# q, k and v from float32 operands, and filling matmuls of float16 with 512 columns

**Profile.** The page is one execution under the profiler, slowest core; times in us unless marked ns, Lnnn a source line. Parts: engine busy times, 40 slices in busy tenths (PEclk is TensorE's granted clock), DMA queues, the critical chain, the costliest instruction groups (busy, mean ns, idle before and its releaser), DMA issues.

```text
span 129.1 us, 3005 instructions; the slowest of 8 cores (127.6 to 129.1 us)
## 1 busy us (share of the span) xinstructions
PE 111.2 (86%) x944; PEld 84.2 (65%) x944; DVE 78.3 (61%) x183; ACT 74.8 (58%) x130; POOL 53.6 (42%) x78
## 2 busy tenths in 40 slices
PE   2998937879899999979999799765999989999980
PEld 2985725676685666622446544354989979899970
DVE  2464999698939897877796956635326652600032
ACT  4001680457767797875796897746752575535520
POOL 6420387413602249899401945200260642524420
PEclk9999999999999999995999999999999999999999
DMA  0998496700897230000000000000000000020002
GB/s 4 196 228 246 112 349 182 144 0 8 246 312 220 58 129 5 5 0 3 5 0 3 3 5 0 0 0 0 8 0 0 3 5 0 0 91 5 0 0 91
DMA packets 5372, 8.59 MB, mean 67 GB/s; under 512 B 1215, under 2 KB 3563, under 8 KB 5358
## 3 DMA queue, kind: packets, MB, share of 16 engines
q1 hardware_dynamic: 5356, 8.41, 23.2%
q10 hardware_dynamic: 2, 0.01, 0.0%
HBM read 7.79 MB, written 0.59 MB: 65 GB/s over the span
## 4 chain that ended last, share of the span: by engine, by line
PE 47%; DVE 25%; issue 11%; DMA 5%; ACT 3%; SPq 3%; POOL 2%; DVEq 1%; POOLq 0%; ACTq 0%
PE ps_b L427 6%; DMA wq_raw_c<-in_L_cond_b_qkv 5%; PE ps_a L292 5%; PE ps_d L483 3%; DVE neg_max L1010 3%; PE ps_d L553 2%; DVE t_lo L929 2%; PE ps_d L560 2%; DVE wide L900 2%; DVE stats L886 2%; PE ps_d L554 2%; PE ps_c L532 2%; PE ps_c L531 2%; PE ps_c L536 2%; POOL rstd L1169 2%
## 5 line engine op out<-in xcount | busy, mean ns | idle before, releaser
L1010 DVE TENSOR_REDUCE neg_max<-ps_b 128x2 f32<-128x512 f32 x32 | 21.1, 684 | 3.8 <-PE ps_b L427 3.6
L1192 POOL TENSOR_TENSOR g_lo<-squares,g_hi 128x256 fp32r<-128x256 f32 x17 | 12.8, 756 | 22.5 <-ACT g_hi L787 22.2
L1195 POOL TENSOR_TENSOR w_lo<-w_raw,w_hi 128x288 fp32r<-128x288 f32 (+1 forms) x15 | 13.0, 896 | 9.6 <-ACT w_hi L756 9.3
L292 PE MATMUL ps_b<-ident 128*128 128x128 f32 x68 | 10.9, 328 | 2.4 <-POOL ident L1202 2.4
L427 PE MATMUL ps_b<-kT,qT 54*128 54x256 f16 x64 | 11.7, 284 | 0.8 <-DVE neg_max L1010 0.6
L292 PEld LDWEIGHTS ps_b<-ident 128*128 128x128 f32 x68 | 10.2, 238 | 2.6 <-issue 2.4
L763 ACT ACTIVATE probs<-ps_c,score_scale 128x1024 f32<-128x1024 f32 x8 | 8.9, 1108 | 2.2 <-PE ps_c L465 2.1
L763 ACT ACTIVATE probs<-ps_a,score_scale 128x1024 f32<-128x1024 f32 x8 | 8.9, 1109 | 0.9 <-PE ps_a L465 0.8
L427 PEld LDWEIGHTS ps_b<-kT,qT 54*128 54x128 f16 x64 | 4.0, 97 | 7.7 <-issue 6.5
L292 PE MATMUL ps_a<-ident 128*128 128x128 f32 x52 | 8.9, 297 | 0.0
L781 ACT ACTIVATE squares<-ps_c,b_cols 128x256 f32<-128x256 f32 x9 | 4.3, 474 | 7.5 <-PE ps_c L537 7.5
(11 more groups left out here) (242 smaller groups left out, 314.2 us busy)
## 6 DMA issues: line engine op xcount, KB each, us to landing
w_raw<-in_L_cond_w SPq DMA_DIRECT2D x1, 1296.0 KB, 10.3
wm<-in_L_cond_w_mod SPq DMA_DIRECT2D x1, 1152.0 KB, 6.1
w_raw<-in_L_cond_w SPq DMA_DIRECT2D x1, 1152.0 KB, 5.9
wq_raw<-in_L_cond_w_qkv SPq DMA_DIRECT2D x3, 288.0 KB, 7.2
res<-in_x SPq DMA_DIRECT2D x2, 288.0 KB, 3.5
wm<-in_L_cond_w_mod SPq DMA_DIRECT2D x1, 576.0 KB
gates<-gates_scratch SPq DMA_DIRECT2D x2, 288.0 KB, 3.5
out_x<-gated SPq DMA_DIRECT2D x4, 144.0 KB, 1.8
```

The costliest lines, as they stand in the source:

```text
L292: pe.matmul(dst[:, 0:P], ident[:, :], ident[:, :], start=True, stop=True)
L1010: dve.tensor_reduce(neg_max[s][:, quad // 2, qt, parity, j:j + 2], ps_max[:, BANK * parity:BANK * (parity + 1)].rearrange("p (j n) -> p j ...
L1192: pool.tensor_tensor(g_lo[s][:, m, :], g_full[:, n % G_BUFS, :], g_hi[s][:, m, :].bitcast(F32), ALU.subtract).then_inc(g_lo_kept, 1)
L1195: pool.tensor_tensor(lo, raw, hi.bitcast(F32), ALU.subtract).then_inc(done, 1)
```

**Starting point.**

| what | before |
|---|---|
| time, median of 3 runs | 131.86 us (131.53 to 132.58) |
| the profiled execution's own time | 130.81 us |
| its span on the slowest core (127.6 to 129.1 over the cores) | 129.1 us |
| TensorE matmuls (PE) busy | 111.2 us, 86% |
| TensorE weight loads (PEld) busy | 84.2 us, 65% |
| VectorE (DVE) busy | 78.3 us, 61% |
| ScalarE (ACT) busy | 74.8 us, 58% |
| GpSimd (POOL) busy | 53.6 us, 42% |
| chain that ended last, by engine | PE 47%, DVE 25%, issue 11%, DMA 5%, ACT 3% |

**Task.**

```python
def _ln(z, scale=None):
    m = jnp.mean(z, axis=-1, keepdims=True)
    v = jnp.mean(jnp.square(z - m), axis=-1, keepdims=True)
    y = (z - m) * jax.lax.rsqrt(v + EPS)
    return y if scale is None else y * scale

mod = jax.nn.swish(c) @ w_mod + b_mod
sh_msa, sc_msa, g_msa, sh_mlp, sc_mlp, g_mlp = jnp.split(mod, 6, axis=1)
xn = _ln(x) * (1 + sc_msa[:, None, :]) + sh_msa[:, None, :]
qkv = xn @ w_qkv + b_qkv
q, k, v = qkv.reshape(B, N, 3, NH, HD).transpose(2, 0, 3, 1, 4)
q = _ln(q, g_q)
k = _ln(k, g_k)
attn = softmax(einsum('bhqd,bhkd->bhqk', q, k) * HD ** (-0.5))
o = einsum('bhqk,bhkd->bhqd', attn, v)
x = x + g_msa[:, None, :] * (o.reshape(B, N, H) @ w_proj + b_proj)
xn2 = _ln(x) * (1 + sc_mlp[:, None, :]) + sh_mlp[:, None, :]
x = x + g_mlp[:, None, :] * (gelu(xn2 @ w1 + b1) @ w2 + b2)
```

**Patch.** For q/k/v, the split into rounded part and remainder goes: TensorE multiplies the float32 tiles `t_full` and `wq_raw` directly, first v (144 columns, which need no centring), then q and k (288 columns each). The last rows keep their split. `t_full` exists once for each sequence; for sequence 0, ScalarE writes its second tile of channels from another bank of PSUM (`TURNED_AT`). `wq_hi`, `wq_lo` and all that wrote them go. The warming matmuls ahead of q/k/v of sequence 0 are 4 instead of 10, and the 8 ahead of sequence 1's modulation go. Between the maxima of sequence 0, `fill` takes the place of `keep_warm`: a float16 identity against 512 columns. The loads of `g_q` and `g_k` are issued earlier, and some VectorE steps change places.

```diff
+                def fill(count, dst):
+                    for _ in range(count):
+                        pe.matmul(dst, ident16[:, :], ident16[:, None, :].broadcast_to([P, BANK // P, P]), start=True, stop=True)
...
-                def qkv_hi(s, t):
-                    if t == 0:
-                        pe.wait_ge(xt_hi_kept, s + 1)
-                        pe.wait_ge(wv_hi_done, 2)
-                        if s > 0:
-                            pe.wait_ge(v_kept, 1)
+                def qkv_v(s, ts):
+                    if s == 0:
+                        pe.wait_ge(wv_in, 16)
+                    else:
+                        pe.wait_ge(xc_full_kept, 2)
+                        pe.wait_ge(v_kept, 1)
+                    for k in range(2):
+                        if s == 0 and k == 1:
+                            pe.wait_ge(xt_full_kept_act, 1)
+                        else:
+                            pe.wait_ge(xt_full_kept, 1 if s == 0 else 2 + k)
+                        for t in ts:
+                            tok, dst = qkv_rows(s, t)
+                            for half in range(2):
+                                pe.matmul(dst[half][:, HID:HALF], t_full[s][:, k, tok],
+                                          wq_raw[:, k, 2 * HID + VH * half:2 * HID + VH * (half + 1)], start=(k == 0), stop=False)
+
+                def qkv_qk(s, t, first=0, last=4):
                     tok, dst = qkv_rows(s, t)
-                    for k in range(2):
-                        if s == 0 and t == 0:
-                            pe.wait_ge(wq_hi_done, k + 1)
-                        for half in (1, 0):
-                            pe.matmul(dst[half], t_hi[s][:, k, tok], wq_hi[:, k, half, :], start=(k == 0), stop=False)
...
+                    for piece in range(first, last):
+                        k, half = piece // 2, piece % 2
+                        if s == 0 and t == 0 and half == 0:
+                            pe.wait_ge(centred, k + 1)
+                        pe.matmul(dst[half][:, 0:HID], t_full[s][:, k, tok], wq_raw[:, k, HID * half:HID * (half + 1)],
+                                  start=False, stop=False)
...
                 turn_mod(0)
-                keep_warm(10)
-                qkv_hi(0, 0)
-                qkv_hi(0, 1)
-                qkv_x_lo(0, 0)
-                qkv_x_lo(0, 1)
-                qkv_w_lo(0, 0)
+                keep_warm(4)
+                qkv_v(0, (0, 1))
+                qkv_qk(0, 0)
                 qkv_c(0, 0)
-                qkv_w_lo(0, 1)
+                qkv_qk(0, 1)
                 qkv_c(0, 1)
                 turn_x(1)
-                keep_warm(8, ps_d[:, MOD_T:])
                 modulate(1)
                 gate_rows_of()
-                qkv_hi(1, 0)
-                qkv_x_lo(1, 0)
+                qkv_v(1, (0,))
+                qkv_qk(1, 0)
+                turn_qk(0, 0)
                 turn_mod(1)
-                qkv_w_lo(1, 0)
                 qkv_c(1, 0)
-                turn_qk(0, 0)
-                qkv_hi(1, 1)
                 turn_qk(0, 1)
-                qkv_x_lo(1, 1)
+                qkv_v(1, (1,))
                 maxima(0, 0, 2)
-                qkv_w_lo(1, 1)
+                qkv_qk(1, 1, 0, 2)
                 maxima(0, 2, 3)
+                qkv_qk(1, 1, 2, 4)
+                maxima(0, 3, 4)
                 qkv_c(1, 1)
-                maxima(0, 3, 4)
                 pe.wait_ge(v_kept, 3)
-                keep_warm(2, ps_a)
-                for u in range(4, 8):
+                fill(2, ps_a[:, BANK:])
+                for u in range(4, 12):
                     maxima(0, u, u + 1)
-                    keep_warm(2, ps_a)
-                for u in range(8, 12):
-                    maxima(0, u, u + 1)
-                    keep_warm(2, ps_a)
+                    fill(2, ps_a[:, BANK:])
...
+                def modulated_k1(s):
+                    act.wait_ge(x_turned, s + 1)
+                    act.wait_ge(columns_set, 4)
+                    act.activation(t_full[s][:, 1, :], ps_c[:, 2 * TOK:3 * TOK], ACT.Identity,
+                                   bias=shift[0][:, s, 1:2], scale=scale[0][:, s, 1:2]).then_inc(xt_full_kept_act, 1)
...
-                modulated_short(0, 0, ps_c, x_turned, xc_hi_kept, xc_full_kept)
-                modulated_hi(0, xt_full_kept, xt_hi_kept)
-                act.wait_ge(wv_in, 16)
-                for k in range(2):
-                    act.activation(wq_hi[:, k, :, HID:HALF], two_halves(wq_raw[:, k, 2 * HID:]), ACT.Copy).then_inc(wv_hi_done, 1)
-                for k in range(2):
-                    act.wait_ge(centred, k + 1)
-                    act.activation(wq_hi[:, k, :, 0:HID], two_halves(wq_raw[:, k, 0:2 * HID]), ACT.Copy).then_inc(wq_hi_done, 1)
...
+                modulated_k1(0)
+                modulated_short(0, 0, ps_c, x_turned, xc_hi_kept, xc_full_kept, TURNED_AT[0][2])
...
                 centre(1)
-                modulated_lo(0, xc_hi_kept, xc_full_kept, xt_hi_kept, xt_lo_kept)
-                dve.wait_ge(wq_hi_done, 1)
-                dve.tensor_tensor(wq_lo[:, 0, :, 0:HID], two_halves(wq_raw[:, 0, 0:2 * HID]), wq_hi[:, 0, :, 0:HID].bitcast(F32),
-                                  ALU.subtract).then_inc(wq_lo_done, 1)
+                short_lo(0)
                 moments_of(1, 1, x_in[1], 16)
...
                 norm_q(0, 0)
-                modulated_lo(1, xc_hi_kept, xc_full_kept, xt_hi_kept, xt_lo_kept)
+                short_lo(1)
                 norm_k(0, 1)
                 norm_q(0, 1)
+                keep_qk_lo(0, 1)
                 set_columns(1)
-                keep_qk_lo(0, 1)
...
-                for k in range(2):
-                    pool.wait_ge(wv_hi_done, k + 1)
-                    low_part(wq_lo[:, k, :, HID:HALF], two_halves(wq_raw[:, k, 2 * HID:]), wq_hi[:, k, :, HID:HALF], wv_lo_done)
...
-                        low_part(wq_lo[:, 1, :, 0:HID], two_halves(wq_raw[:, 1, 0:2 * HID]), wq_hi[:, 1, :, 0:HID], wq_lo_done)
```

More of the change, by code:

```diff
@@ L61, in cond_block_kernel @@
         gates_dram = nc.dram_tensor("gates_scratch", [SEQ, 2, HID], F32).ap()
-        wq_hi = sb("wq_hi", [P, 2, 2, HALF], F32R)
-        wq_lo = sb("wq_lo", [P, 2, 2, HALF], F32R)
         wq_c = sb("wq_c", [CK, 2, HALF], F32R)
@@ L111, in cond_block_kernel @@
         t_c = [sb(f"t_c{s}", [P, TOK], F32R) for s in range(SEQ)]
-        t_full = sb("t_full", [P, 3, TOK])
+        t_full = [sb(f"t_full{s}", [P, 3, TOK]) for s in range(SEQ)]
         v = [sb(f"v{s}", [P, TT, NH, 32]) for s in range(SEQ)]
@@ L182, in cond_block_kernel @@
             "mod_kept", "gates_kept", "mod_turned", "columns_set", "gains")
-        (means, centred, rest_mean, rest_centred, wq_hi_done, wq_lo_done, wv_hi_done, wv_lo_done, wqc_hi_done,
+        (means, centred, rest_mean, rest_centred, wqc_hi_done,
          wqc_done, wp_hi_done, wp_lo_done, w1_hi_done, w1_lo_done, w2_hi_done, w2_lo_done, w2b_done) = sems(
-            "means", "centred", "rest_mean", "rest_centred", "wq_hi_done", "wq_lo_done", "wv_hi_done", "wv_lo_done",
+            "means", "centred", "rest_mean", "rest_centred",
             "wqc_hi_done", "wqc_done", "wp_hi_done", "wp_lo_done", "w1_hi_done", "w1_lo_done", "w2_hi_done",
             "w2_lo_done", "w2b_done")
-        (ln_stats, ln_var, ln_eps, ln_rstd, xhat_ready, x_turned, xt_hi_kept, xt_full_kept, xt_lo_kept,
+        (ln_stats, ln_var, ln_eps, ln_rstd, xhat_ready, x_turned, xt_full_kept, xt_full_kept_act, xc_lo_kept,
          xc_hi_kept, xc_full_kept, lc_hi_kept, lc_full_kept) = sems(
-            "ln_stats", "ln_var", "ln_eps", "ln_rstd", "xhat_ready", "x_turned", "xt_hi_kept", "xt_full_kept",
-            "xt_lo_kept", "xc_hi_kept", "xc_full_kept", "lc_hi_kept", "lc_full_kept")
+            "ln_stats", "ln_var", "ln_eps", "ln_rstd", "xhat_ready", "x_turned", "xt_full_kept", "xt_full_kept_act",
+            "xc_lo_kept", "xc_hi_kept", "xc_full_kept", "lc_hi_kept", "lc_full_kept")
         (qkv_done, squared, raw_kept, v_kept, ssq_ready, seeded, newton0, newton1, q_gained, q_normed, k_normed, qk_hi_kept, qk_lo_kept, qk_lo_kept_dve,
@@ L215, in heads @@
             return u.rearrange("p (h d) -> p h d", d=HD)
+        TURNED_AT = ((0, 2, 3), (0, 1, 2))
         SHIFT_SCALE = ((0, HID), (3 * HID, 4 * HID))
@@ L250, in _ @@
                 sp.dma_start(res[1][:, :, :], x_t[1]).then_inc(x_in[1], 16)
+                sp.dma_start(gqk[:, 0, :], g_q.partition_broadcast(P)).then_inc(g_in, 16)
+                sp.dma_start(gqk[:, 1, :], g_k.partition_broadcast(P)).then_inc(g_in, 16)
                 sp.dma_start(wm[:, 0:2, 2 * HID:], two_tiles(w_mod)[:, :, 2 * HID:]).then_inc(wm_b_in, 16)
                 sp.dma_start(wm[0:REST, 2, 2 * HID:], w_mod[2 * P:HID, 2 * HID:]).then_inc(wm_b_in, 16)
-                sp.dma_start(gqk[:, 0, :], g_q.partition_broadcast(P)).then_inc(g_in, 16)
-                sp.dma_start(gqk[:, 1, :], g_k.partition_broadcast(P)).then_inc(g_in, 16)
```

(95 more changed lines are left out.)

**Predicted.** Up to sequence 0's maxima the kernel was taken as bound by a chain mostly through VectorE. Gains of 3.8 us in the head and 0.5 us from the fill sum to 4.3 us: 127.5 us, range 125.0 to 130.3.

**Effect.** Slower: a run takes 1.2% more time than it did.

The changed kernel is 1.2% slower: 133.19 us median of 20 runs (131.77 to 136.21) against 131.97 us before, ratio 1.0121 with a 95% interval of 1.0092 to 1.015. The profiled execution took 132.5 us, with a span of 130.7 us on its slowest core. Over the 160 cores of the 20 runs the mean span is 128.7 us, as in the kernel before (128.5 and 128.7 us, 56 cores each, in the runs beside the experiments); the slowest core of a run took 131.6 us on the mean, against 130.3 and 130.4. So the loss is one of the slowest core.

A forecast was written before the change was run, and what follows sets the result against it.

The forecast's parts named there:

- The head gains 3.8 us: Head, up to sequence 0's maxima: VectorE loses 3.85 us of split work, so the chain shortens by 3.8 us.
- Sequence 1 pays 1.0 us for float32, and the eight warming matmuls, 2.0 us, go: count zero: Sequence 1 on TensorE: float32 q/k/v costs 1.0 us more, removed warming matmuls ahead free 2.0 us; counted as zero.
- All of it lies on the path, and the later stages only move earlier: Whole kernel: the full 4.3 us lies on the path, and stages after the gains just start earlier.
- The wider fill gains at most 0.5 us: Between sequence 0's maxima: TensorE's turn shortens, but VectorE is busy 8.50 of 9.0 us, so at most 0.5 us.
- It ends slower if TensorE drops to 1.2 GHz in the head: Head, fewer warming matmuls: half speed adds 7.9 us, about 135 us; slower by over 1% had chance 0.06.

**Why the prediction was wrong.**

The forecast was 127.5 us, a gain of 4.3 us; measured was a loss of 1.2% (133.19 against 131.97 us). The main cause of the loss is TensorE's clock. The change made TensorE reach the modulation of sequence 1 early and at the same time took away the matmuls that had filled the time there and, in part, between the maxima. On five of eight cores TensorE stood idle for 2.5 to 3.5 us until the second load of the modulation weights had landed, and was then granted half its clock. With the eight warming matmuls and the float32 filling put back into the changed kernel (both warmings), the cores took 126.1 us on the mean, against 129.3 us for the changed kernel and 128.7 us for the kernel before on the same chip; their granted clock was 0.99 instead of 0.96. These are means over the cores that kept clear of a clock of 0.81, which many cores of these later runs had from about 20 us on. In the 20 runs that gave the 133.19 us no core had it, and the mean core took 128.7 us, no more than in the kernel before: what the head gained, the rest of the kernel lost again, and more than that on the slowest core of each run.

Point by point:

- *The head gains 3.8 us.* Right, and a little more. On the slowest cores TensorE began sequence 1's transposes at 22.85 us instead of 26.66; each core compared with itself, they came 2.6 to 4.8 us earlier, 4.2 on the mean. q/k/v of sequence 0 ended at 22.45 us, where 22.9 had been worked out from the price of float32 matmuls.
- *Sequence 1 pays 1.0 us for float32, and the eight warming matmuls, 2.0 us, go: count zero.* This is the step that failed. The eight matmuls were priced as work on the path alone. They stood where TensorE, once it was early, has to wait for 1.3 MB of `w_mod`: before, the load landed at 23.8 us (mean of the eight cores) and was needed at 29.2 us on the slowest core; after, it landed at 25.6 us on the mean, 27.0 on the slowest core, and could be used from 23.7 us. The prediction has no row of that load and no term for waiting on it. On the slowest core the modulation began at 27.22 us, only 2.0 us earlier than before, and the half clock that followed cost 2.6 us up to the transposes of q and k. The maxima began at 39.35 us, as before (39.37).
- *All of it lies on the path, and the later stages only move earlier.* Wrong on the five slow cores, which began the maxima at most 2.7 us earlier, two of them less than 1 us, and ended later than before. On the three cores that waited least it held but for one stretch: core 6 began the maxima at 34.2 us instead of 39.3 and ended at 124.0 us instead of 127.9. The stretch is that from the first maxima to the transposes of the last ones, 18.4 to 18.5 us on all eight cores where it was 17.1 before, so 1.3 us went there at full clock too, as the next point tells.
- *The wider fill gains at most 0.5 us.* Right in size, wrong in its effect. From the first maxima to the transposes of the first half's maxima the changed kernel took 12.0 us, and 12.5 with the float32 filling put back; the transposes of the second half came 18.4 to 18.5 us after the first maxima in both, so the 0.5 us did not last. The kernel before took 11.3 us for the first of these and 17.1 for the second: 2.3 us of float32 q/k matmuls of sequence 1 now stand between the first maxima, where 1.1 us of split ones stood. The forecast had set sequence 1's extra 1.0 us against the eight warming matmuls, and not here. And the float16 filling more often let the clock fall after it, between 52 and 64 us (on 13 of 24 cores, with the float32 filling on one of 16): putting the latter back was worth 1.1 to 1.7 us of mean span.
- *It ends slower if TensorE drops to 1.2 GHz in the head.* The mechanism was named and given little weight; the place was wrong. In the head of the slowest core the granted clock was 1.00 from 14 to 26 us. One core of eight did fall there (core 1, 0.69 from 14 to 22 us; in the kernel before three did, 0.85 to 0.87), and it was still among the three fastest. On the slowest core it fell behind the first long pause, to 0.57 from 26 to 34 us, and again to 0.67 from 90 to 94 us.

The clock's fall after a pause is what the Trainium skill's page "TensorE: Matmul & The Clock Gate" leads one to expect; its section "Part 1: The HAM clock gate (the "warmup" mystery)" says that "the default state is throttled, and activity releases the throttle". The trace of the changed kernel agrees: the cores that idled 2.48 us or more ahead of the modulation fell to 1.2 GHz, those that idled 1.59 us or less did not. Shorter pauses went either way elsewhere: in the kernel with the loads of g_q and g_k issued still earlier, three cores fell after idling 1.19 to 1.49 us for the load, and a pause of 1.32 us one step later cost one core its clock and two others not. So the length of the pause alone does not decide.

The rival, that the two small loads moved ahead of `w_mod` were the cause, explains a part: with these two loads issued still earlier, out of the way of `w_mod`, half the cores no longer waited for `w_mod` and the mean span was 127.3 us, yet the clock still fell on four of six cores, and beside the warming matmuls the order of the loads gave only 0.2 us more. The other rival, that float32 matmuls simply take too long on TensorE, accounts for the 1.3 us in the maxima and not for the loss: the kernel with both warmings runs the same float32 matmuls and more, and its cores clear of the 0.81 clock are the fastest of all.

Why the changed kernel with both warmings is nevertheless not faster as a whole in these runs is open: in each of its ten executions at least two cores ran at a clock of 0.81. What sets that off was not tried. Open too is why the clock falls near 90 us, where the pauses are those of the kernel before.

**What to carry to other kernels.**

A filling matmul is not only time on the path: here it bridged a wait and held the clock. Before one is taken out, look up when the data behind it land, on every core, since the slowest core sets the time. An engine made early gains only up to the next transfer, so the trace of that transfer belongs in the sum. And a change that leaves spans of the cores far apart is read by putting the fastest core beside the slowest: the row at which they part shows where to look for the cause.

**What the runs showed of the hardware.**

The clock of 0.81 had not been expected. In the profiled executions it starts between 18 and 22 us, within q/k/v of sequence 0, and lasts to the end. By the mean clock of a core it always took both cores of a pair (0 and 1, 2 and 3, 4 and 5, 6 and 7): in four executions cores 2 and 3 alone, in one all eight. It was seen on 126 of 272 cores in the experiments, all with q/k/v from float32, on none of 112 of the kernel before on the same chips, and on none of 160 in the 20 runs of the result. A core in it took 131 to 139 us.

The Trainium skill's page "TensorE: Matmul & The Clock Gate", section "Seeing it yourself", tells of a peak-current limiter that takes a whole die to 13/16 of the clock, 81.2%, while three or more of its cores run dense matmuls. The level agrees with 0.81 here; a whole die does not, as the pairs of cores show.

Two small loads of 9 KB each delay a large one that is issued behind them, by how much is not settled. With them ahead of the 1.3 MB of `w_mod` it was issued at 15.2 us and landed at 25.6; with them ahead of the wait, at 14.2 and 23.7: 1.0 us of issue, 1.8 us of landing, means of the eight cores of one execution each. With the eight warming matmuls in both kernels the same edit moved the issue by 0.9 us (15.3 to 14.4) and the landing by only 0.5 us (25.2 to 24.7).
